# A four-graph GNN kernel: halves of the nodes in the last graph, b2 moved, GpSimd's wide work reassigned, and new orders

**Profile.** One profiled execution on the slowest core, in us unless ns is written; L12 is line 12 of the kernel. 1 busy time (PEld: TensorE's weight loads), 2 busy tenths in 40 slices (PEclk: granted clock), 3 DMA queues, 4 the chain that ended last, 5 costly groups with the idle time before them and its releaser, 6 DMA issues. The chain is left out here.

```text
span 158.9 us, 3113 instructions; the slowest of 8 cores (157.6 to 158.9 us)
## 1 busy us (share of the span) xinstructions
PE 137.3 (86%) x896; PEld 120.8 (76%) x896; DVE 126.8 (80%) x436; ACT 100.7 (63%) x271; POOL 51.5 (32%) x63
## 2 busy tenths in 40 slices
PE   0749979897599999998979998999996999998882
PEld 0647557776498899997969997999985998876662
DVE  0338899999999999989769989938859958879731
ACT  1206569796728899997786985538921256658670
POOL 2101662799677305160220026000065111042110
PEclk9999999999999999999999999999999999999999
DMA  4998300000000000000000000000000000000122
GB/s 103 244 317 229 136 0 0 0 6 0 0 2 4 0 0 2 0 6 0 2 0 4 0 0 0 4 0 4 0 0 4 0 0 0 0 4 2 72 114 78
DMA packets 4220, 5.32 MB, mean 33 GB/s; under 512 B 334, under 2 KB 2668, under 8 KB 4204
## 3 DMA queue, kind: packets, MB, share of 16 engines
q1 hardware_dynamic: 4148, 5.12, 10.8%
q10 hardware_dynamic: 56, 0.01, 0.0%
HBM read 4.08 MB, written 1.05 MB: 32 GB/s over the span
## 5 line engine op out<-in xcount | busy, mean ns | idle before, releaser
L1345 PE MATMUL ps<-Wo_lo,cat_hi 128*128 128x258 f32 x64 | 18.6, 290 | 2.6 <-DVE cat_lo L1019 2.1
L898 ACT ACTIVATE work<-work,row_min_h 128x256 f32<-128x256 f32 x32 | 16.1, 510 | 4.6 <-DVE row_min_h L1176 4.4
L1176 DVE CUSTOM_DVE_ANT_0 work<-work,mask_first 128x256 f32<-128x256 f32 x40 | 17.6, 475 | 1.6 <-ACT work L890 1.6
L1345 PE MATMUL ps<-Wo_hi,cat_lo 128*128 128x258 f32 x64 | 18.1, 282 | 0.0
L1345 PE MATMUL ps<-Wo_hi,cat_hi 128*128 128x258 f32 x64 | 18.0, 282 | 0.0
L1403 PE MATMUL ps<-ident,work 128*128 128x128 f32 x96 | 15.5, 279 | 2.3 <-POOL work L799 0.8
L1202 DVE SCALAR_TENSOR_TENSOR work<-work,ps 128x512 f32<-128x512 f32 (+1 forms) x21 | 13.5, 655 | 4.2 <-POOL work L807 3.6
L807 POOL TENSOR_SCALAR work<-work 128x512 f32<-128x512 f32 x3 | 6.6, 2199 | 30.0 <-ACT work L925 30.0
L925 ACT ACTIVATE work<-ps 128x512 f32<-128x512 f32 (+1 forms) x21 | 11.8, 578 | 5.7 <-PE ps L1428 4.0
L890 ACT ACTIVATE work<-ps,fcol_heads 128x256 f32<-128x256 f32 x32 | 13.3, 483 | 3.0 <-PE ps L1393 3.0
L1403 PEld LDWEIGHTS ps<-ident,work 128*128 128x128 f32 x96 | 10.9, 140 | 5.3 <-POOL work L799 1.9
(11 more groups left out here) (149 smaller groups left out, 402.6 us busy)
## 6 DMA issues: line engine op xcount, KB each, us to landing
x_in<-in_x SPq DMA_DIRECT2D x4, 256.0 KB, 7.9
work<-in_L_gnn_W_heads SPq DMA_DIRECT2D x2, 512.0 KB, 6.7
work<-in_L_gnn_W_out SPq DMA_DIRECT2D x3, 256.0 KB, 7.9
out<-x SPq DMA_DIRECT2D x3, 256.0 KB, 2.0
adj_sb<-in_adj SPq DMA_DIRECT2D x1, 256.0 KB, 8.6
x<-in_L_gnn_W_out SPq DMA_DIRECT2D x1, 256.0 KB, 9.5
Wu<-in_L_gnn_w SPq DMA_DIRECT2D x1, 256.0 KB, 7.9
Wd<-in_L_gnn_w SPq DMA_DIRECT2D x1, 256.0 KB, 8.6
```

The lines of the kernel that those rows point to most:

```text
L898: nc.scalar.activation(probs[n][:, m, :], probs[n][:, m, :], ACT.Exp, scale=-1.0, bias=row_min[n][:, m:m + 1], accum_out=row_sum[n][:, m:m ...
L1176: nc.vector.tensor_tensor_reduce(probs[n][:, m, :], probs[n][:, m, :], mask[:, m, :], -1.0, 3e38, ALU.add, ALU.min, row_min[n][:, m:m + 1] ...
L1345: ins = nc.tensor.matmul(out_ap, l, r, start=first and i == 0, stop=final and i == 2)
```

**Timings so far.**

| | before |
|---|---|
| median of the runs | 160.47 us (lowest 160.14) |
| the profiled execution | 160.68 us, span 158.9 us on its slowest core |
| TensorE, VectorE busy | 137.3 us (86%), 126.8 us (80%) |
| ScalarE, GpSimd busy | 100.7 us (63%), 51.5 us (32%) |
| spans of the eight cores | 157.6 to 158.9 us |

**Reference program.**

```python
h = jnp.maximum(_layernorm(x, axis=-1), 0.0)        # x: [32, 256, 256], 4 graphs of 256 nodes a core
x = x + _L0_gnn_ref(h, adj, ...)
h = jnp.maximum(_layernorm(x, axis=-1), 0.0)
x = x + _L1_gnn_ref(h, adj, L1_gnn_W, L1_gnn_a)

def _gat_heads(x, adj, W, a):                        # dense attention over the 256 nodes
    Wh = jnp.einsum('bnf,hfo->bhno', x, W)
    f1 = jnp.einsum('bhno,ho->bhn', Wh, a[:, :O])
    f2 = jnp.einsum('bhno,ho->bhn', Wh, a[:, O:])
    e = f1[:, :, :, None] + f2[:, :, None, :]
    e = jnp.where(e > 0, e, LEAKY_ALPHA * e)
    e = jnp.where(adj[None, None] > 0, e, NEG_INF)
    attn = jax.nn.softmax(e, axis=-1)
    return jnp.einsum('bhnm,bhmo->bhno', attn, Wh)

# _L0_gnn_ref: four heads, then one ("merge"), then a feed-forward part and a norm
h = jax.nn.elu(_gat_heads(enc_inputs, adj, W_heads, a_heads))
h = jnp.transpose(h, (0, 2, 1, 3)).reshape(B, N, -1)
out = _gat_heads(h, adj, W_out[None], a_out[None])[:, 0]
out = jax.nn.elu(out)
ffn = jnp.maximum(out @ w1 + b1, 0.0) @ w2 + b2
y = ffn + out
return (y - mu) / jnp.sqrt(var + LN_EPS) * ln_gamma + ln_beta

# _L1_gnn_ref ("last"): one head of width 128, slope 0.2, no elu
return jnp.concatenate([out, h], axis=-1)
```

**Patch.**

- Graph 0's norm, transpose and relu go by halves of the nodes. The small late vectors (a_out, a_last, gamma, beta, b1 and now b2) are transposed on TensorE after these steps instead of before them.
- In graph 3 all from the merge head's inversion on goes by halves of the nodes: transpose, attend, elu, feed-forward, both norms and the last head, with the output stored by halves of nodes. Before, some of these steps went by halves of the features or banks.
- b2 no longer enters PSUM as two products with rows of ones. ScalarE (VectorE for graph 0) adds it to elu's result in a new tile, which the transposes of the feed-forward part then read.
- The negated means are gone; the norms subtract the mean. GpSimd gives up the scales, clips, one norm, one residual and the split of b2. All orders and PSUM places are new, and the products that stood ahead of the last attend now stand first on TensorE.

Orders of the first graph on TensorE and VectorE (an entry is the position of the step for graphs 0 to 3):

```diff
-    "turn_a": (0,),
-    "spread_a 1": (1,),
-    "spread_a 0": (2,),
-    "spread_a 2": (3,),
-    "turn_b": (4,),
-    "spread_a 3": (5,),
-    "spread_b 0": (6,),
-    "turn_x": (7, 14, 37, 46),
-    "spread_b 2": (8,),
...
+    "turn_a": (2,),
+    "spread_a 1": (3,),
+    "spread_a 0": (4,),
+    "spread_a 2": (5,),
+    "turn_x m1": (6, None, None, None),
+    "spread_a 3": (7,),
+    "turn_x m0": (8, None, None, None),
+    "whole 0 1": (9,),
+    "whole 1 1": (10,),
+    "turn_b": (11,),
+    "whole 1 0": (12,),
+    "fcol": (13, None, None, None),
+    "turn_x": (None, 14, 28, 60),
+    "spread_b 0": (15,),
...
-    "mean_and_var x": (3, 15, 33, 67),
-    "keep_late": (4,),
-    "norm_x": (5, 17, None, 71),
-    "fold_heads 0 0": (6,),
...
+    "stats x m1": (1, None, None, None),
+    "aggregate x m1": (2, None, None, None),
+    "var_eps x m1": (3, None, None, None),
+    "stats x m0": (4, None, None, None),
+    "aggregate x m0": (5, None, None, None),
+    "var_eps x m0": (6, None, None, None),
+    "norm_x m1": (7, None, None, None),
+    "fold_heads 0 0": (8,),
+    "norm_x m0": (9, None, None, None),
+    "fold_heads 1 0": (10,),
+    "fold_heads 0 1": (11,),
...
+    "keep_late": (20,),
+    "split_folds 0": (21,),
+    "norm_x": (None, 22, 41, 91),
```

The last graph's late steps on TensorE and VectorE:

```diff
+    "turn merge m1": (None, None, None, 118),
+    "attend merge m1": (None, None, None, 121),
+    "turn last": (122, 132, 139, None),
+    "ffn_up m0": (None, None, None, 124),
+    "ffn_up m1": (None, None, None, 125),
+    "ffn_down m0": (None, None, None, 126),
+    "ffn_down m1": (None, None, None, 127),
+    "attend last": (129, 134, 141, None),
+    "turn_x1 m0": (None, None, None, 135),
+    "turn_x1 m1": (None, None, None, 136),
+    "turn last m0": (None, None, None, 142),
+    "turn last m1": (None, None, None, 143),
...
+    "invert merge m0": (None, None, None, 199),
+    "invert merge m1": (None, None, None, 202),
+    "scale merge m1": (None, None, None, 204),
...
+    "stats y m0": (None, None, None, 217),
+    "aggregate y m0": (None, None, None, 218),
+    "var_eps y m0": (None, None, None, 219),
+    "gamma_y m0": (None, None, None, 220),
+    "stats y m1": (None, None, None, 221),
+    "aggregate y m1": (None, None, None, 222),
+    "make_x1 m0": (None, None, None, 223),
+    "var_eps y m1": (None, None, None, 224),
+    "stats x1 m0": (None, None, None, 225),
+    "gamma_y m1": (None, None, None, 226),
+    "aggregate x1 m0": (None, None, None, 227),
+    "make_x1 m1": (None, None, None, 228),
+    "var_eps x1 m0": (None, None, None, 229),
+    "stats x1 m1": (None, None, None, 230),
+    "aggregate x1 m1": (None, None, None, 231),
```

GpSimd's whole list, before and after:

```diff
 GPSIMD = {
-    "rsqrt x": (0, 2, 12, 20),
-    "w_lo 1 1": (1,),
-    "w_lo 0 1": (3,),
-    "w_lo 1 0": (4,),
-    "w_lo 0 0": (5,),
-    "scale h2": (6, None, None, None),
-    "scale h0": (7, 22, None, None),
-    "scale h1": (8, None, None, None),
-    "o_hi 2": (9,),
-    "o_lo 2": (10,),
-    "o_lo 1": (11,),
-    "split_lo h2": (13, None, None, None),
-    "norm_x": (None, None, 14, None),
-    "o_lo 0": (15,),
-    "o_lo 3": (16,),
-    "split_lo h0": (17, None, 27, None),
-    "split_b2": (18,),
-    "scale h3": (None, 19, None, None),
-    "scale merge": (21, None, None, None),
-    "clip h1": (None, 23, None, None),
-    "split_lo h3": (None, 24, None, None),
-    "clip h0": (None, 25, None, None),
-    "split_lo h1": (None, None, 26, None),
-    "rsqrt y": (28, 32, 34, 37),
-    "clip h3": (None, None, None, 29),
-    "residual": (None, 30, None, None),
-    "rsqrt x1": (31, 33, 35, 39),
-    "second_half": (36, 38, None, 40),
+    "rsqrt x m1": (0, None, None, None),
+    "rsqrt x m0": (1, None, None, None),
+    "w_lo 0 1": (2,),
+    "w_lo 0 0": (3,),
+    "w_lo 1 1": (4,),
+    "w_lo 1 0": (5,),
+    "rsqrt x": (None, 6, 8, 10),
+    "o_lo 1": (7,),
+    "o_hi 0": (9,),
+    "o_hi 3": (11,),
+    "o_lo 2": (12,),
+    "split_lo h1": (13, 17, None, None),
+    "o_lo 0": (14,),
+    "o_lo 3": (15,),
+    "split_lo h2": (16, None, None, None),
+    "split_lo h3": (None, 18, None, 20),
+    "rsqrt y": (19, 21, 24, None),
+    "rsqrt x1": (22, 23, 26, None),
+    "second_half": (25, None, None, 31),
+    "rsqrt y m0": (None, None, None, 27),
+    "rsqrt y m1": (None, None, None, 28),
+    "rsqrt x1 m0": (None, None, None, 29),
+    "rsqrt x1 m1": (None, None, None, 30),
...
+SYNC = {
+    "store": (0, 1, 2, None),
+    "store m0": (None, None, None, 3),
+    "store m1": (None, None, None, 4),
+}
```

The addition of b2:

```diff
+                if m is not None:
+                    last.then_inc(up_made.on["pe"], 1)
+
+            def ffn_down(g, m=None):
+
+                freed(pe, "ffn_down" if m is None else f"ffn_down m{m}", g)
+                pe.wait_ge(*(b2_added.whole("add_b2", g) if m is None else b2_added.half("add_b2", g, m)))
                 to = half_banks("ffn_down", g, D)
-                nodes = [slice(m * P, (m + 1) * P) for m in range(M)]
-
-                for m in range(M):
+
+                for at in halves_of(m):
                     for k in range(K):
-                        nc.tensor.matmul(to[m][:, k * P:(k + 1) * P], elu_from("merge")[:, k, nodes[m]], ident[:],
-                                         is_transpose=True, start=k == 0 and (m == 0 or g in FINE), stop=False, skip_group_check=True)
-                for m in range(M):
-                    nc.tensor.matmul(to[m], ones_rows[:], b2_split[:], start=False, stop=False, skip_group_check=True)
+                        nc.tensor.matmul(to[at][:, k * P:(k + 1) * P], elu_b2[:, k, nodes(at)], ident[:],
+                                         is_transpose=True, start=k == 0 and at == halves_of(m)[0], stop=False, skip_group_check=True)
                 for k in range(K):
-                    pe.wait_ge(*after(up_relu, g, per=K, i=upto(g, k)))
-                    for m in range(M):
-                        last = nc.tensor.matmul(to[m], ff[:, k, nodes[m]], Wd[:, k, :], start=False, stop=k == K - 1,
+                    if k == 0 or m is None:
+                        pe.wait_ge(*up_relu.half("ffn_relu", g, k if m is None else m))
+                    for at in halves_of(m):
...
+            def add_b2(g, m=None):
+
+                if g > 0:
+                    act.wait_ge(*y_made.whole("ffn_down", g - 1))
+                else:
+                    act.wait_ge(*late_kept.whole("keep_late", 0))
+                act.wait_ge(*(elu_done.whole("elus merge", g) if m is None else elu_done.half("elus merge", g, m)))
+                for k in range(K):
+                    last = nc.scalar.activation(elu_b2[:, k, nodes(m)], elu_from("merge")[:, k, nodes(m)], ACT.Identity,
+                                                bias=b2_col[:, k:k + 1])
+                last.then_inc(b2_added.on["act"], 1)
+
...
-            def split_b2():
-
-
-                nc.gpsimd.tensor_copy(ones_rows[:], ones[:])
-                chained(nc.gpsimd.tensor_copy(b2_split[:], zeros[:]))
-                chained(nc.gpsimd.tensor_tensor(signs[:], ident[0:2, 0:1], ident[0:2, 1:2], ALU.subtract))
-                pool.wait_ge(loaded_b2, 16)
-                chained(nc.gpsimd.tensor_copy(b2_hi[:], b2_rows[:]))
-                pool.wait_ge(set_up_pool, chain[0])
-                pool.nop(nofuse=True)
-                chained(nc.gpsimd.tensor_scalar(b2_signed[:], b2_hi[:].bitcast(F32), signs[:], 1.0, ALU.mult, ALU.mult))
-                chained(nc.gpsimd.tensor_scalar(b2_second[:], b2_rows[:], ident[0:2, 1:2], 1.0, ALU.mult, ALU.mult))
-                pool.wait_ge(set_up_pool, chain[0])
-                nc.gpsimd.tensor_tensor(b2_split[0:2, :], b2_signed[:], b2_second[:], ALU.add).then_inc(b2_ready, 1)
```

The norms by halves, and without the negated mean:

```diff
+            def stats(g, n, m=None):
+
+                finished, step = NORMED[n]
+                if g > 0:
+                    for reached in ln_rstd.all(f"rsqrt {n}", g - 1) + finished.all(step, g - 1):
+                        dve.wait_ge(*reached)
                 if n == "x":
                     dve.wait_ge(x_loaded[g], 16)
-                for m in range(M):
+                for at in halves_of(m):
                     if n == "x1":
-                        dve.wait_ge(*after(x1_done, g, per=M, i=m + 1))
+                        dve.wait_ge(*x1_done.half("make_x1", g, at))
                     if n == "y":
-                        dve.wait_ge(*after(y_made, g, per=M, i=upto(g, m)))
-                    rows = half_banks("ffn_down", g, D)[m] if n == "y" else {"x": x_in, "x1": x1}[n][g][:, m, :]
-                    last = nc.vector.bn_stats(ln_stats[n][:, m, :], rows)
...
+            def var_eps_of(g, n, m=None):
+
+                at = slice(0, M) if m is None else slice(m, m + 1)
+                dve.wait_ge(*ln_chain.whole(ln_name("aggregate", n, m), g))
+                nc.vector.tensor_scalar(var_eps[n][:, at], moments[n][:, at, 1], LN_EPS, None, ALU.add).then_inc(ln_chain.on["dve"], 1)
...
+            def normalise(g, n, m, src, dst, finished):
+
```

(234 more changed lines are left out.)

1299 lines of the change are left out of this document (622 added, 677 removed).

**Forecast.** The prediction took two ends and a crowded middle, with VectorE full, to set the time: 160.5 - 3.5 (start) - 0.5 (middle) - 1.5 (end) = 155.0 us, between 151.5 and 158.8.

**After the run.** The kernel now needs 7.9% less time.

The changed kernel takes 147.90 us (median of 4 runs, 147.57 to 148.17); the kernel before took 160.47 us beside it (median of 3, 160.14 to 161.32; with a fourth of 169.17 us the median is 160.89 us). The ratio is 0.9206, with a 95% interval of 0.9156 to 0.9255. The profiled execution has a span of 146.2 us against 158.9 us.

What follows compares the result with a forecast made beforehand.

Steps and rivals of the forecast that it cites:

- the middle was priced at 0.5 us: Middle, VectorE busy 15.57 of 16 us from 24 to 40 us: GpSimd's work lands on VectorE and ScalarE; 0.5 us gained.
- the light GpSimd frees a little of VectorE: VectorE beside GpSimd: less wide GpSimd work shortens VectorE's operations, such as a norm of 2.44 against 0.73 us; 0.5 us.
- the early start is worth 3.5 us: Start: with late vectors later, first value products start near 9 instead of 13.92 us; 3.5 us counted, VectorE's folds limiting it.
- way to the other side: Full VectorE middle takes GpSimd's work as 3 us net, stalls TensorE, loses the early start: 164 us; chance of slower 0.05.
- the two products for b2 count for nothing, and the dropped negated means only make room for GpSimd's work: b2's products leave TensorE, counted as nothing; dropped means and high-part copies given to ScalarE free about what GpSimd hands over.
- the halves of the last graph save 1.5 us at the end: End, 31.2 us after the last merge product: handing on half steps saves some 0.4 us at four or five steps; 1.5 us.

**Why the prediction was wrong in size, and which steps missed.**

The direction was right. The forecast was 155.0 us, 151.5 to 158.8, a gain of 5.5 us. The time is 147.90 us against 160.47 us before, a gain of 12.6 us.

**The main cause is that TensorE no longer stands idle in the middle, and the new order of the steps, with a GpSimd out of their way, did that.** Between the first head rows and the last merge product the kernel takes 95.5 us instead of 106.0 us. TensorE's idle time there fell from 8.3 us to 0.5 us (slowest cores, from 24 us to the keeping of the last merge product: 103.71 - 95.41 us of work before, 88.79 - 88.32 us now); the other 2.6 us are less TensorE work in that stretch. With the new orders but all the old operations (b2 by products, negated means, the last graph whole) the stretch took 98.1 us with 1.95 us of idle time. With the old orders and the same two other edits, late vectors later and a light GpSimd, it took 107.3 us with 8.0 us idle. So orders, PSUM places, graph 0's first steps by halves and the split of work between ScalarE and VectorE, which were not taken apart, are worth 9.2 us there; about 1.1 us of this is a clock that fell in the old order, as its one core with the full clock took 106.2 us. They need the light GpSimd: with its fourteen wide steps put back in the new order the kernel took 155.12 us, and this stretch 102.4 us.

The orders do not make the whole time. With the old operations the new orders took 157.29 us, since the end, from the last merge product on, grew to 37.4 us from 31.2 us. The new operations bring the end down to 32.5 us and the time to 147.90 us.

**Step: the middle was priced at 0.5 us, since VectorE is full there and work only moves.** This is the step that failed, and by the most: the middle got 10.5 us shorter. That VectorE is full is true from 24 to 49 us, before and after (24.40 and 24.43 us of 25). The prediction read it from 16 us of the middle; from 49 us on VectorE was busy for 67.9 us of 78.7 before. Nor did a full VectorE hold TensorE: TensorE was busy for 21.29 us of those 25 before and is busy for 24.53 us of them now. In the old list the first merge product stands at place 38 of TensorE's steps and all six values of graph 2 come behind it, at 41 to 66; in the new one these six stand at 40 to 48 and that product at 55. Which of the moved steps matter most was not tried. The prediction took each engine's busy share for its room, and did not ask how much TensorE stood still in the middle.

The Trainium skill, "PSUM — Partial Sum Buffer", section "Engine vs sequencer instructions", says that the queues of ScalarE, VectorE and GpSimd are strictly first in, first out, and that products start and complete in program order. The trace of the new order with the old operations agrees: gamma stood behind a clip that waited 1.74 us for ScalarE, and TensorE waited 1.50 us for gamma.

**Step: the light GpSimd frees a little of VectorE.** Its worth depends on the order. In the old order, taking the wide steps off GpSimd gave nothing (161.37 and 161.45 us): TensorE then waited 2.6 us for scales on ScalarE and 1.6 us for a copy of VectorE's. In the new order, putting them back cost 7.2 us.

**Step: the early start is worth 3.5 us.** The size was nearly right: the head rows start 3.6 us earlier (16.96 against 20.57 us). In the new order the late vectors put back early cost 4.9 us (152.78 us): the head rows came 4.7 us later, and the rest of the kernel took as long as before. In the old order the same vectors put later left the time unchanged (ratio 0.9997, 0.9965 to 1.0029), although the head rows came 1.8 us earlier. The prediction's way to the other side, that a full VectorE in the middle takes the earlier start, is not what happened there: on the cores whose clock stayed full the gain reached the end (a median span of 156.05 us, against 158.3 us for such cores before), and on the others TensorE's clock fell to half for a while between 17 and 24 us. In the profiled execution of the changed kernel no core's clock falls before 130 us.

**Step: the two products for b2 count for nothing, and the dropped negated means only make room for GpSimd's work.** Undersized. Against the changed kernel with graph 3 whole (151.90 us), having the products and the negated means back took 157.29 us, 5.4 us more. This pair also holds gamma's place moved by 2.5 positions, and 1.5 us of the difference are a wait of TensorE's for that gamma: here the negated mean cost more by gamma's standing behind it than by its own 0.16 us. The rest was not divided, and b2 alone was not tried.

**Step: the halves of the last graph save 1.5 us at the end.** The mechanism was right and undersized: with graph 3 made whole the end took 35.9 us instead of 32.5 us, so the halves give 3.4 us. But the sum for the end failed in sign: it took 32.5 us against 31.2 us before. The new order loses more there than the halves give. The inversion of graph 0's last head stands on VectorE at place 232, behind most of graph 3's norm steps; ScalarE waits 2.90 us for it, TensorE 2.27 us, and the last norm's transpose queues behind the late products. With that one inversion at place 216.5 the kernel took 144.78 us and the end 29.3 us.

**What to carry to other kernels.**

Ask first how much the engine that should be the limit stands idle in the long middle: 8 us of idle time there is the largest gain on offer, however full the engine beside it is. In fixed lists, single edits price badly: two edits that together left the old order's time where it was (160.91 us) cost 7.2 and 4.9 us when each was undone in the new one. Judge a step by the order it will stand in. Before you say that a busy engine absorbed a gain, look at each core's clock: here the cores that kept it had the gain. And look after a reordering for a small step, such as an inversion of 0.13 us, that is needed early by another engine and stands late in its list.

**What the runs showed of the hardware.**

VectorE's operations with two inputs in SBUF ran slower beside a busy GpSimd; those with one input in PSUM did not. Groups by form, first the kernel before, then the changed one:

```profile
L1065 DVE CUSTOM_DVE_ANT_0 x<-work,late 128x256 f32<-128x256 f32 x12 | 6.4, 566 | 0.0
L1019 DVE TENSOR_TENSOR val_lo<-ps,val_hi 128x344 fp32r<-128x344 f32 x12 | 6.0, 504 | 0.3 <-ACT val_hi L839 0.3
```

```profile
L1127 DVE TENSOR_TENSOR val_lo<-ps,val_hi 128x344 fp32r<-128x344 f32 x12 | 6.0, 505 | 0.1
L1173 DVE CUSTOM_DVE_ANT_0 x<-work,late 128x256 f32<-128x256 f32 x12 | 4.5, 417 | 0.0
```

The fold of two SBUF inputs went from 566 to 417 ns, the low part of the values from 504 to 505 ns. The kernel before alone shows it too, over its eight cores: the folds that overlapped a GpSimd operation took 595 ns on average, the others 420 ns; the low parts 503 and 502 ns. The Trainium skill, "SBUF — State Buffer", section "SBUF: two separate sides", says that a VectorE operation with two SBUF inputs and a GpSimd operation that reads SBUF lock one pair of ports against each other for the whole instruction; these rows agree. The norm, with one SBUF input, took 2.44 us for two operations beside GpSimd at the start of the kernel before and takes 0.73 us in the changed one.

TensorE's clock: in the changed kernel's profiled core it fell to half behind an idle time of 2.27 us, at 129 us (0.65 from 130 to 135 us), and stayed at 1.00 in the same stretch when that wait was gone. Ahead of the idle time, from 125 to 129 us, TensorE had been busy for 3.98 us of 4. All eight cores of the changed kernel had this dip, somewhere between 130 and 139 us, and none of them with the inversion earlier. In the old order with the earlier start it fell to 0.57 on core 1 between 20 and 24 us. From 16 to 20 us TensorE had been busy there for 3.46 us of 4, and for 3.48 us on core 0, which kept the full clock: the busy share before does not tell the two apart. Whether the eight products that now stand first (1.51 to 3.59 us) keep it up at the start was not tried.
